# Remainders of rounded inputs taken by GpSimd instead of VectorE in an attention kernel

## What was changed

In the seven periods the four remainders of v and the four of r for tile tau+1 are computed by GpSimd (`pool`) in place of VectorE (`dve`), with the same operands, waits and signals, at new places in GpSimd's order. The remainders of the weights and of tile 0 stay on VectorE. The two lines around `scale_and_offset` are folded into one with the same meaning.

```diff
--- before.py
+++ after.py
@@ -1732,14 +1732,29 @@
                 pool.wait_ge(S["scanned"], 2 * u + 2)
                 pool.dma_start(unit[:, c % 2, NUM, :], sums_of[:, c % 2, 0, 0:TT], accum_op=ALU.add).then_inc(S[f"num_added{u % 2}"], 16)
 
+            def v_rest(tau, ck):
+                pool.wait_ge(S["v_hi_ready"], CK * (tau - 1) + ck + 2)
+                pool.tensor_tensor(low(VJ, ck), mix_slot(4 * VJ + ck), v_high(tau, ck).bitcast(F32), ALU.subtract).then_inc(S["v_lo_ready"], 1)
+
+            def r_rest(tau, ck):
+                pool.wait_ge(S["r_hi_ready"], CK * tau + ck + 2)
+                pool.tensor_tensor(low(RJ, ck), mix_slot(4 * RJ + ck), r_high(tau, ck).bitcast(F32), ALU.subtract).then_inc(S["r_lo_ready"], 1)
+
             def period(tau):
                 add_prev(tau, 0)
-                if has(tau, 2) and not first(tau): scale_and_offset(1, tau + 2)
-                if first(tau): scale_and_offset(1, tau + 2)
+                if has(tau, 2): scale_and_offset(1, tau + 2)
+                v_rest(tau + 1, 0)
                 add_prev(tau, 1)
+                v_rest(tau + 1, 1)
+                v_rest(tau + 1, 2)
                 if not first(tau): ln2_inv_std(tau - 1)
+                v_rest(tau + 1, 3)
+                r_rest(tau + 1, 0)
                 add_prev(tau, 2)
+                r_rest(tau + 1, 1)
                 if not first(tau): add_residual(tau - 1)
+                r_rest(tau + 1, 2)
+                r_rest(tau + 1, 3)
                 add_prev(tau, CK - 1)
                 if has(tau, 1) and not first(tau): ln3_inv_std(tau - 1)
 
@@ -1918,12 +1933,6 @@
                 dve.wait_ge(S["mix_used"], 8)
                 dve.tensor_tensor(ffn_w[:, VJ, :], weights[:, VJ, :], wv_hi[:, :, :].rearrange("p k d -> p (k d)").bitcast(F32),
                                   ALU.subtract).then_inc(S["v_lo_ready"], 1)
-
-            def v_rest(tau, ck):
-                if not has(tau, 0):
-                    return
-                dve.wait_ge(S["v_hi_ready"], CK * (tau - 1) + ck + 2)
-                dve.tensor_tensor(low(VJ, ck), mix_slot(4 * VJ + ck), v_high(tau, ck).bitcast(F32), ALU.subtract).then_inc(S["v_lo_ready"], 1)
 
             def gap_scan(tau, c):
 
@@ -2293,13 +2302,10 @@
                 mix(tau + 1, VJ, 2)
                 den_scan(tau, 1)
                 e_times_v(tau, 1)
-                v_rest(tau + 1, 0)
                 r_times_v(tau, 1)
                 num_scan(tau, 1)
                 gap_scan(tau, 2)
-                v_rest(tau + 1, 1)
                 gap_taken(tau, 2)
-                v_rest(tau + 1, 2)
                 num_gated(tau, 0)
                 recip_times_sum(tau, 0)
                 recip_times_num(tau, 0)
@@ -2307,26 +2313,21 @@
                 refined(tau, 0)
                 mix(tau + 1, RJ, 0)
                 den_scan(tau, 2)
-                v_rest(tau + 1, 3)
                 mix(tau + 1, RJ, 1)
                 e_times_v(tau, 2)
                 num_scan(tau, 2)
-                r_rest(tau + 1, 0)
                 r_times_v(tau, 2)
                 mix(tau + 1, RJ, 2)
                 gap_scan(tau, 3)
                 mix(tau + 1, RJ, 3)
                 gap_taken(tau, 3)
                 shift(tau + 2)
-                r_rest(tau + 1, 1)
                 num_gated(tau, 1)
                 recip_times_sum(tau, 1)
                 recip_times_num(tau, 1)
-                r_rest(tau + 1, 2)
                 refined(tau, 1)
                 diff(tau + 2, 0)
                 diff(tau + 2, 1)
-                r_rest(tau + 1, 3)
                 mix(tau + 2, KJ, 0)
                 den_scan(tau, 3)
                 e_times_v(tau, 3)
```

## What the kernel has to compute

```python
shifted = jnp.pad(x, ((0, 0), (1, 0), (0, 0)))[:, :-1]
xk = x * time_mix_k + shifted * (1 - time_mix_k)
xv = x * time_mix_v + shifted * (1 - time_mix_v)
xr = x * time_mix_r + shifted * (1 - time_mix_r)
k = jnp.einsum('btc,dc->btd', xk, Wk)
v = jnp.einsum('btc,dc->btd', xv, Wv)
r = jnp.einsum('btc,dc->btd', xr, Wr)
sr = jax.nn.sigmoid(r)
rwkv = sr * rwkv_linear_attention(time_decay, time_first, k, v)
return jnp.einsum('btd,cd->btc', rwkv, Wo)
...
x = x + _layernorm(_L0_attn_ref(_layernorm(x, axis=-1), ...), axis=-1)
x = x + _layernorm(_L0_ffn_ref(_layernorm(x, axis=-1), ...), axis=-1)
```

## The kernel as it stood

| | us |
|---|---|
| three runs | 1174.88, 1176.29, 1180.71 |
| median | 1176.29 |
| span of the profiled execution (its own time is not listed apart) | 1177.0 |
| TensorE (PE) busy over the span | 1088.5 (92%) |
| VectorE (DVE) busy | 833.5 (71%) |
| ScalarE (ACT) busy | 738.6 (63%) |
| GpSimd (POOL) busy | 349.2 (30%) |

### Profiler output for the unedited kernel

How to read it: one execution, slowest core, us unless ns; L and a number is a source line. 1 busy time by engine, 2 the same in 40 slices (tenths; PEclk the granted TensorE clock), 3 DMA queues, 4 the chain that set the end, 5 groups by cost and what they waited for, 6 DMA issues and landing times.

```text
span 1177.0 us, 16362 instructions
## 1 busy us (share of the span) xinstructions
PE 1088.5 (92%) x5208; PEld 801.3 (68%) x5208; DVE 833.5 (71%) x1951; ACT 738.6 (63%) x1285; POOL 349.2 (30%) x326
## 2 busy tenths in 40 slices
PE   5989999999999967989999999999999999999953
PEld 3556657475655723767887788888888888888831
DVE  4699999999999977988989744544454454445274
ACT  2676989989899896742242355655565565556243
POOL 2021332323242212200000135443444444443255
PEclk9999999999999988999999999999999999999977
DMA  8423355563636557983342369999999899897698
GB/s 318 178 65 76 59 136 132 135 144 72 143 76 122 115 154 211 247 319 120 111 148 77 111 191 257 247 273 262 249 257 274 259 251 272 246 244 199 158 329 326
DMA packets 89766, 222.53 MB, mean 189 GB/s; under 512 B 11344, under 2 KB 11472, under 8 KB 87248
## 3 DMA queue, kind: packets, MB, share of 16 engines
q1 hardware_dynamic: 60720, 156.98, 37.8%
q0 software_dynamic: 28960, 64.50, 29.4%
HBM read 145.93 MB, written 59.28 MB: 174 GB/s over the span
## 4 chain that ended last, share of the span: by engine, by line
PE 41%; DMA 12%; DVE 3%; issue 3%; ACT 1%; POOL 1%; POOLq 0%; SPq 0%; DVEq 0%
DMA ysh<-k_sb,mixf 9%; PE bank L906 7%; PE bank L717 4%; PE bank L719 4%; PE bank L718 4%; PE bank L735 4%; PE bank L736 4%; PE bank L737 4%; PE bank L921 2%; PE bank L922 2%; PE bank L923 2%; PE bank L895 2%; DMA xnd<-ysh 2%; PE bank L559 1%; DVE stats L2615 1%
## 5 line engine op out<-in xcount | busy, mean ns | idle before, releaser
L1791 POOL DMA_INDIRECT ysh<-k_sb,mixf x64 | 119.7, 1871 | 176.6 <-DMA ysh<-k_sb,mixf 96.4
L648 PE MATMUL bank<-mix_ring,weights 128*128 128x512 f32 x288 | 126.0, 593 | 1.9 <-DVE mix_ring L1903 1.9
L666 PE MATMUL bank<-weights,rw 128*128 128x512 f32 x256 | 117.3, 612 | 8.9 <-ACT sr L1023 5.2
L1767 POOL DMA_INDIRECT xres<-h,mixf x48 | 49.6, 1033 | 227.8 <-DVE mixf L2534 218.0
L1274 ACT ACTIVATE k_sb<-bank 128x512 f32<-128x512 f32 x64 | 38.2, 597 | 120.2 <-PE bank L719 120.2
L2548 DVE TENSOR_TENSOR run_max<-run_max 128x256 f32<-128x256 f32 x64 | 27.2, 426 | 119.8 <-ACT e_split L1581 119.8
L717 PE MATMUL bank<-h_high,ffn_w 128*128 128x512 f32 x256 | 103.2, 403 | 2.7 <-ACT k_sb L1274 1.4
L735 PE MATMUL bank<-ffn_w,s_split 128*128 128x512 f32 x256 | 102.8, 402 | 0.0
L736 PE MATMUL bank<-ffn_w,s_split 128*128 128x512 f32 x256 | 101.2, 395 | 0.0
L648 PEld LDWEIGHTS bank<-mix_ring,weights 128*128 128x128 f32 x288 | 54.5, 190 | 68.0 <-issue 63.3
L737 PE MATMUL bank<-ffn_w,s_split 128*128 128x512 f32 x256 | 100.8, 394 | 0.0
(11 more groups left out here) (257 smaller groups left out, 2732.4 us busy)
## 6 DMA issues: line engine op xcount, KB each, us to landing
wkv<-in_w SPq DMA_DIRECT2D x96, 512.0 KB, 5.1
state<-in_w SPq DMA_DIRECT2D x32, 512.0 KB, 5.0
wkv<-recur POOLq DMA_DIRECT2D x62, 256.0 KB, 4.0
h<-xres SPq DMA_DIRECT2D x8, 1024.0 KB, 4.4
xin<-h SPq DMA_DIRECT2D x8, 1024.0 KB, 7.9
xin<-in_x SPq DMA_DIRECT2D x7, 1024.0 KB, 10.7
xres<-in_x POOLq DMA_DIRECT2D x7, 1024.0 KB, 12.9
x<-xres SPq DMA_DIRECT2D x7, 1024.0 KB, 5.8
```

The lines of the kernel that those rows point to most:

```text
L648: mm = pe.matmul(bank[:, d, :], W(j)[:, ck, d * P:(d + 1) * P], mix_slot(4 * j + ck), start=(ck == 0), stop=(ck == CK - 1))
L666: mm = pe.matmul(odd[:, s, :], rw[:, ck, s * P:(s + 1) * P], W(3)[:, ck, :], start=(ck == 0), stop=(ck == CK - 1))
L1791: pool.indirect_dma_start(t["ysh"], bass.IndirectOffsetOnAxis(ap=scatter_token[:, e % IB:e % IB + 1], axis=0), e_out[q], None, compute_op= ...
```

## Forecast, written ahead of the run

TensorE was taken to bound the steady periods. A delay of 15 us at most, reduced by about a third to some 10, less 2 to 3 from the first period, gave about 7 us slower: 1183 us, range 1171 to 1196.

## On the chip

Change in run time: +2.7%.

The changed kernel takes 1208.21 us (median of 4 runs, 1202.96 to 1214.27) against 1175.59 us for the kernel before (4 runs, one more than in the table of times before, 1174.75 to 1180.71). The ratio is 1.0266, with a 95% interval of 1.0221 to 1.0312: slower by 2.7%, and outside the forecast range.

The account below looks back on a forecast made before the run.

Parts of the forecast that it names:

- The direction, slower: Sign of the whole-kernel forecast: about 7 us slower; chance 0.55 for slower, 0.28 within 0.5%, 0.17 faster by over 0.5%.
- the wait to which the prediction put the loss: TensorE waiting for the fourth v chunk's remainder, queued on GpSimd behind the second normalisation's inverse deviation: 2.5 us per period.
- TensorE is the bound, and VectorE's relief buys little: Steady periods: TensorE busy 49.82 of 50 us, so 5.4 us off VectorE per period buys back only a few tenths.
- the first period, for which 2 to 3 us were forecast: First period, without the normalisation: VectorE full, TensorE 3.34 us idle; relieving VectorE gives back 2 to 3 us.
- later periods, for which a few tenths were: Periods after the first: VectorE's relief can buy back only the few tenths of a us that TensorE idles.
- Eight operations of 1.27 us fit into GpSimd's idle time and cost VectorE nothing: Each period: eight remainders on GpSimd add 10.2 us, fitting its idle time in sum; no cost to VectorE counted.
- The fourth v chunk's remainder comes late, behind the normalisation, and costs 2.5 us per period: GpSimd's order in the six periods with the second normalisation: remainder delayed 2.5 us each, 15 us at most.
- ScalarE comes earlier, as VectorE runs ahead, and gives a third of the loss back: ScalarE's sums of squares in the second normalisation: slightly earlier, returning about a third, leaving some 10 us lost.

## Looking back

### Why the prediction was wrong

The direction, slower, was forecast, at 1183 us within 1171 to 1196; the kernel took 1208.2, with a loss of 32.6 us instead of 7. That the sign came out right was luck: the wait to which the prediction put the loss is not what made the kernel slower.

The main cause is that VectorE and GpSimd do not work at the same time on such operands. A two-input operation of VectorE that comes upon a remainder already running on GpSimd stands still until that is done, and the other way round: a scan of 1.28 us took 2.29, a subtraction of 0.68 us behind two remainders 3.07. Over the periods VectorE lost 63 us to such standing and was relieved of 38 us of remainders, 25 us to the bad; the feed-forward stage began 26.3 us later. With unrelated subtractions on GpSimd, whose results nobody awaits, and no remainders computed anywhere, the kernel took 1216.5 us; with fills of about the same length in their place, which read nothing, 1175.3.

Point by point:

- TensorE is the bound, and VectorE's relief buys little: right in sum, wrong in its place. With the remainders computed nowhere, TensorE was busy for 250.00 of 250 us, the kernel took 1178.5 us, against 1161 to 1185 for the kernel before, run beside it, and the next stage began 2.7 us earlier. But the first period, for which 2 to 3 us were forecast, gave nothing (TensorE was busy for 46.67 of 50 us, before for 46.66, at a granted clock of 0.97 instead of 1.00), and later periods, for which a few tenths were, gave 1.2 us each.
- Eight operations of 1.27 us fit into GpSimd's idle time and cost VectorE nothing: this step failed. It added up each engine's time as if they were independent. The 1.27 us came from the end of the kernel; in the periods a remainder took 1.67 (v) or 1.84 us (r) in the mean. And the sum left out what GpSimd does to VectorE, which was busy for 48 of 50 us, almost wholly with two-input operations; it put that at nothing, and it came to 63 us. With exclusion the change swaps 0.68 us of VectorE's time for up to 1.25 us in which it stands.
- The fourth v chunk's remainder comes late, behind the normalisation, and costs 2.5 us per period: the stall was there, 3.24 us in the period looked at, but it was not the cause. With that remainder put ahead of the normalisation the kernel took 1205.3 us and reached the next stage at 461.0 instead of 460.0 us. With unrelated subtractions, for which TensorE never waits, it waited for VectorE instead, 11.0 us in 250.
- ScalarE comes earlier, as VectorE runs ahead, and gives a third of the loss back: VectorE did not run ahead. From 60 to 430 us ScalarE's wait for VectorE's subtraction ahead of the exponentials rose from 14.9 us before to 39.8.

The Trainium skill has this on the page "SBUF — State Buffer", section "SBUF: two separate sides": the port pair that the two engines share is "an exclusive lock, not a bandwidth split", taken for a whole instruction by whichever starts first, a GpSimd operation or a VectorE operation in a 2-port mode or with two SBUF inputs, the last only against a GpSimd operation that reads SBUF. The traces agree on two inputs: a scan took 2.29 instead of 1.28 us against a subtraction and 1.28 against a fill. Whether the copy that the fills held up ran in such a mode is not shown.

### What to carry to other kernels

Before elementwise work moves from VectorE to GpSimd, count as VectorE's own every microsecond that GpSimd will read, wherever VectorE has two-input operations back to back: here 1.25 us of standing for 0.68 us of relief. Idle time of GpSimd is not a place for such work while VectorE is full. Work that reads nothing, as the fills did, cost no time here; whether stretches in which VectorE waits would serve was not tried. And when a wait names an engine, look whether the lengths of the other engines' operations have changed before the queue is put in another order.

### What the runs showed of the hardware

Exclusion goes by whole instructions. Of VectorE's 382 two-input operations from 60 to 440 us 49 were lengthened, by 0.88 us at least, and each of them ran alongside a remainder. Who goes next when both engines have work ready isn't settled: a VectorE subtraction of 0.68 us was overtaken by a second remainder and took 3.07, and a remainder of 1.25 us waited for two VectorE operations and took 2.36, but a VectorE scan right behind those two had to stand itself (2.29 us instead of 1.28).

The waiting counts as busy time in the profile. VectorE showed 47.70 of 50 us busy with 59 operations where it had 48.11 with 71: a steady busy share with fewer operations is the sign of it.

The scan with one broadcast input, the running maximum, kept its length of 1.26 us, and that is no proof that such a scan goes free: in all 13 places where it met a remainder it had started first, and the remainder took 1.59 to 1.92 us.

A fill on GpSimd, which reads nothing, left VectorE's two-input operations alone, but not its copies of 4 columns: 0.68 to 1.36 us under fills, 0.17 without.
